# CIN recommender tower: layer 1's squares as split fp32r passes, with their own PSUM bank and per-group staging

### What does this kernel compute?

```python
e = stack([tbl_f[ids[:, f]] for f in range(32)], axis=1)        # [512, 32 fields, 32 dims], float32
x0, prev, outs = e, e, []
for W in (filter_0, filter_1):                                  # 1024 x 128 and 4096 x 128
    z = einsum('bhd,bmd->bhmd', x0, prev).reshape(b, h * m, d)  # products of fields, dim by dim
    cur = relu(einsum('bpd,pn->bnd', z, W[0]))
    prev = cur; outs.append(cur)
z = sum(concatenate(outs, axis=1), axis=-1)                     # [512, 256]
h = concatenate([z, dense_ctx], axis=1)                         # [512, 272]
h = maximum(h @ W_top1 + b_top1, 0); h = maximum(h @ W_top2 + b_top2, 0)
y = h @ W_top3
```

### Which lines change?

The squares are no longer kept in float32. ScalarE squares a pair sum in place in PSUM and copies it to an fp32r tile z_hi; VectorE subtracts that from the bank into z_lo; TensorE runs three fp32r passes (w0q_hi z_hi, w0q_lo z_hi, w0q_hi z_lo) in place of one float32 matmul, with w0q split once at the start. One PSUM bank, ps_u, serves all pair sums and transposes; ScalarE's product ring keeps three banks, and VectorE's goes from four to three. Rows are staged (high and low parts, tail products) for one group at a time, two groups ahead, in place of half a tile at a time. The order is by 16 steps of a group, each one ScalarE bank and one VectorE bank; layer 1 of the next group ends at step 13 of 16, in place of the third bank of the third dim. Features are folded per tile, the first three tiles' in the loop, in place of three tiles at once in the last group. Warm-up matmuls go from 28 to 16.

The diff, cut to its core:

```diff
-ACT_BANKS = (0, 2, 4, 6)
-DVE_BANKS = tuple(hq for hq in range(HQ) if hq not in ACT_BANKS)
...
-ACT_RING, DVE_RING, PROD_RING = 3, 4, 2 * ACT_C
-STT_N = DVE_N * H_BANK
+STEPS, STEPS_CHUNK = D_GROUP * HQ // 2, HQ // 2
+ACT_RING, DVE_RING, PROD_RING = 3, 3, 2 * STEPS_CHUNK
+STT_N = STEPS * H_BANK
 SUM_N = 2 * D_GROUP
-assert ACT_C == 4
-SUMS_AT = {(0, 1): 0, (0, 4): 1, (0, 7): 2, (1, 2): 3}
-TAIL_L1_AT = (0, 6)
-PAIRS_L1_AT = {(1, 0): 0, (1, 4): 1, (1, 7): 2, (2, 2): 3}
-TURN_AT = (2, 4)
-HIGH_AT, LOW_AT = (2, 6), (3, 0)
-PIECES = {0: (slice(0, 4), slice(4, 8), slice(8, DIM))} | {t: (slice(0, DIM // 2), slice(DIM // 2, DIM)) for t in range(1, TILES)}
-STAGE_GROUP, STAGE_PLACES = GROUPS_TILE - 2, ((0, 2), (1, 0))
-FIRST_GATHERS = 8
-WARM_UPS, WARM_AFTER = 28, 28
-LO_CHUNKS, LO_RING = 8, 4
+SUMS_AT = {0: 0, 3: 1, 6: 2, 9: 3}
+L1_AT = {4: 0, 7: 1, 10: 2, 13: 3}
+TURN_AT = 12
+X_HIGH_AT, T_HIGH_AT, HIGH_AT = 1, 4, 13
+TAIL_MADE_AT, X_LOW_AT, T_LOW_AT, LOW_AT, S1_AT = 1, 2, 5, 13, 15
+FINISH_AT = {7: 0, 8: 1, 10: 2}
+FOLD_AT = {4: 0, 11: 1, 12: 2, 14: 3}
+Z_LO_RING = 2
+FIRST_GATHERS = 12
+WARM_UPS, WARM_AFTER = 16, 28
+LO_CHUNKS, LO_RING = 8, 3
 EARLY = slice(0, TILES - 1)
...
-        xn = sb("xn", [P, 2, DIM, ROWS], f32r)
-        tail_raw = sb("tail_raw", [P, DIM, TAIL])
+        xn = sb("xn", [P, 2, D_GROUP, ROWS], f32r)
+        tail_raw = sb("tail_raw", [P, 2, D_GROUP, TAIL])
         xt = sb("xt", [P, 2, D_GROUP * P], f32r)
-        squares = sb("squares", [P, KQ, D_GROUP * P])
+        z_hi = sb("z_hi", [P, KQ, D_GROUP * P], f32r)
+        z_lo = sb("z_lo", [P, Z_LO_RING, D_GROUP * P], f32r)
         w0m = sb("w0m", [P, KQ, MAPS])
         w0m_b = sb("w0m_b", [P, KQ, MAPS])
-        w0q = sb("w0q", [P, KQ, MAPS])
+        w0q = w0m_b
+        w0q_hi = sb("w0q_hi", [P, KQ, MAPS], f32r)
+        w0q_lo = sb("w0q_lo", [P, KQ, MAPS], f32r)
...
-        ps_c1, ps_act, ps_dve = banks[0], banks[1:1 + ACT_RING], banks[1 + ACT_RING:]
+        ps_c1, ps_u, ps_act, ps_dve = banks[0], banks[1], banks[2:2 + ACT_RING], banks[2 + ACT_RING:]
...
+        def sums_bank(n, kq):
+            return ps_act[kq - 1] if n == 0 and kq else ps_u
...
             def turn(n):
-                bank = ring_bank("turn", n)
-                t, d0 = n // GROUPS_TILE, D_GROUP * (n % GROUPS_TILE)
-                pe.wait_ge(staged, 2 * (piece_of(n) + 1))
-                ring_free("turn", n)
+                pe.wait_ge(staged, 2 * (n + 1))
+                if n >= 1:
+                    pe.wait_ge(low_squared, KQ * n)
                 for c in range(D_GROUP):
-                    last = nc.tensor.transpose(bank[0:ROWS, c * P:(c + 1) * P].bitcast(f32r), xn[:, t % 2, d0 + c, :], ident_r[:, :])
+                    last = nc.tensor.transpose(ps_u[0:ROWS, c * P:(c + 1) * P].bitcast(f32r), xn[:, n % 2, c, :], ident_r[:, :])
                 last.then_inc(turned, 1)
-            def pair_sums(n, kq, bank):
+            def pair_sums(n, kq):
                 if kq == 0:
                     pe.wait_ge(evacuated, n + 1)
-                nc.tensor.matmul(bank[:, :], pick[0:ROWS, kq, :], xt[0:ROWS, n % 2, :], start=True, stop=True).then_inc(summed, 1)
+                elif n >= 1:
+                    pe.wait_ge(low_squared, KQ * n + kq)
+                nc.tensor.matmul(sums_bank(n, kq)[:, :], pick[0:ROWS, kq, :], xt[0:ROWS, n % 2, :],
+                                 start=True, stop=True).then_inc(summed, 1)
             def tail_layer1(n):
                 if n >= 1:
@@ -274,50 +245,50 @@
                 nc.tensor.matmul(ps_c1[:, :], w0t_r[0:ROWS, :], xt[0:ROWS, n % 2, :], start=True, stop=False)
             def pairs_layer1(n, kq):
-                pe.wait_ge(squared, KQ * n + kq + 1)
-                last = nc.tensor.matmul(ps_c1[:, :], w0q[:, kq, :], squares[:, kq, :], start=False, stop=kq == KQ - 1)
-                if kq == KQ - 1:
-                    last.then_inc(l1_done, 1)
+                low = z_lo[:, (KQ * n + kq) % Z_LO_RING, :]
+                pe.wait_ge(squared, 2 * (KQ * n + kq + 1))
+                nc.tensor.matmul(ps_c1[:, :], w0q_hi[:, kq, :], z_hi[:, kq, :], start=False, stop=False)
+                nc.tensor.matmul(ps_c1[:, :], w0q_lo[:, kq, :], z_hi[:, kq, :], start=False, stop=False)
+                pe.wait_ge(low_squared, KQ * n + kq + 1)
+                nc.tensor.matmul(ps_c1[:, :], w0q_hi[:, kq, :], low, start=False, stop=kq == KQ - 1).then_inc(l1_steps, 1)
+            def products_bank(g, s, hq, bank, full):
+                c = s // STEPS_CHUNK
+                hi, lo = (x[:, g % 2, c * P:(c + 1) * P] for x in (c1_hi, c1_lo))
+                cols = slice(hq * BANK, (hq + 1) * BANK)
+                nc.tensor.matmul(bank[:, :], hi, w1_hi[:, cols], start=True, stop=False)
+                nc.tensor.matmul(bank[:, :], hi, w1_lo[:, cols], start=False, stop=False)
+                if hq == 0 and s == 0:
+                    pe.wait_ge(lo_ready, g + 1)
+                nc.tensor.matmul(bank[:, :], lo, w1_hi[:, cols], start=False, stop=True).then_inc(full, 1)
             def group(g):
                 pe.wait_ge(hi_ready, g + 1)
-                for c in range(D_GROUP):
-                    hi, lo = (x[:, g % 2, c * P:(c + 1) * P] for x in (c1_hi, c1_lo))
-                    for hq in range(HQ):
-                        if g + 1 < GROUPS:
-                            if (c, hq) in SUMS_AT:
-                                kq = SUMS_AT[c, hq]
-                                ring_free("sums", KQ * (g + 1) + kq)
-                                pair_sums(g + 1, kq, ring_bank("sums", KQ * (g + 1) + kq))
-                            if (c, hq) == TAIL_L1_AT:
+                for s in range(STEPS):
+                    k, hq = STEPS * g + s, 2 * (s % STEPS_CHUNK)
+                    if k >= ACT_RING:
+                        pe.wait_ge(products, k + 1 - ACT_RING)
+                    products_bank(g, s, hq, ps_act[k % ACT_RING], act_full)
+                    if g + 1 < GROUPS:
+                        if s in SUMS_AT:
+                            pair_sums(g + 1, SUMS_AT[s])
+                        if s in L1_AT:
+                            if L1_AT[s] == 0:
                                 tail_layer1(g + 1)
...
+                            pairs_layer1(g + 1, L1_AT[s])
+                    if g + 2 < GROUPS and s == TURN_AT:
+                        turn(g + 2)
+                    if g == GROUPS - 1 and s == TURN_AT:
+                        turn_features(EARLY, ps_c1)
+                    if k >= DVE_RING:
+                        pe.wait_ge(stt_done, H_BANK * (k + 1 - DVE_RING))
+                    products_bank(g, s, hq + 1, ps_dve[k % DVE_RING], dve_full)
...
-                pair_sums(0, kq, ps_dve[kq])
+                pair_sums(0, kq)
             tail_layer1(0)
-            turn(1)
             for kq in range(KQ):
                 pairs_layer1(0, kq)
+            turn(1)
             for g in range(GROUPS):
...
+            def x_high_part(n):
+                t = n // GROUPS_TILE
+                if n == 0:
                     act.wait_ge(most_gathered, 16 * WARM_AFTER)
...
+                if n % GROUPS_TILE == 0:
+                    act.wait_ge(gathered[t], 16 * (FIELDS if t else FIELDS - WARM_AFTER))
+                if n >= 2:
+                    act.wait_ge(turned, n - 1)
+                nc.scalar.activation(xn[:, n % 2, :, X_HI], x_rows(n), ACT.Copy).then_inc(x_high, 1)
+            def tail_high_part(n):
+                act.wait_ge(tail_made, n + 1)
+                both = xn[:, n % 2, :, TAIL_AT:ROWS].rearrange("p d (r f) -> p d r f", f=TAIL)[:, :, 0:3:2, :]
+                raw = tail_raw[:, n % 2, :, :].unsqueeze(2).to_broadcast([P, D_GROUP, 2, TAIL])
+                nc.scalar.activation(both, raw, ACT.Copy).then_inc(tail_high, 1)
             def evacuate(n):
                 act.wait_ge(turned, n + 1)
-                nc.scalar.activation(xt[0:ROWS, n % 2, :], ring_bank("turn", n)[0:ROWS, :], ACT.Copy).then_inc(evacuated, 1)
-            def square(n, kq, bank):
-                act.wait_ge(summed, KQ * n + kq + 1)
-                nc.scalar.activation(squares[:, kq, :], bank[:, :], ACT.Square).then_inc(squared, 1)
+                nc.scalar.activation(xt[0:ROWS, n % 2, :], ps_u[0:ROWS, :], ACT.Copy).then_inc(evacuated, 1)
+            def square(n, kq):
+                k, bank = KQ * n + kq, sums_bank(n, kq)
+                act.wait_ge(summed, k + 1)
+                nc.scalar.activation(bank[:, :], bank[:, :], ACT.Square).then_inc(squared, 1)
+                act.wait_ge(squared, 2 * k + 1)
+                if n >= 1:
+                    act.wait_ge(l1_steps, KQ * (n - 1) + kq + 1)
+                nc.scalar.activation(z_hi[:, kq, :], bank[:, :], ACT.Copy).then_inc(squared, 1)
             def high_part(n):
...
+                    if g + 1 < GROUPS:
+                        if s in SUMS_AT:
+                            square(g + 1, SUMS_AT[s])
+                        if s == HIGH_AT:
```

(160 more changed lines are left out.)

136 lines of the change are left out of this document (21 added, 115 removed).

### What did one profiled run look like?

How to read it: one execution, slowest core, us unless ns; L and a number is a source line. 1 busy time by engine, 2 the same in 40 slices (tenths; PEclk the granted TensorE clock), 3 DMA queues, 4 the chain that set the end, 5 groups by cost and what they waited for, 6 DMA issues and landing times.

```text
span 960.9 us, 13378 instructions
## 1 busy us (share of the span) xinstructions
PE 905.2 (94%) x3752; PEld 688.6 (72%) x3752; DVE 746.5 (78%) x2281; ACT 699.0 (73%) x2295; POOL 706.6 (74%) x422
## 2 busy tenths in 40 slices
PE   1389999999999999999999999999999999999979
PEld 0257777776777777776777777776777777777755
DVE  4046988789878887789888777888988778877891
ACT  4067777778777777778877777777877777787752
POOL 6747888897888888887788888967566667667652
PEclk9999999999999999999999999999999999999989
DMA  6000000000000000000000000000000000000000
GB/s 171 13 6 4 4 4 4 4 4 2 3 4 3 3 3 3 4 3 3 3 3 4 2 4 4 3 2 0 2 1 1 0 1 1 1 1 1 1 1 0
DMA packets 9330, 6.81 MB, mean 7 GB/s; under 512 B 4279, under 2 KB 7959, under 8 KB 9256
## 3 DMA queue, kind: packets, MB, share of 16 engines
q0 software_dynamic: 4096, 2.11, 1.6%
q1 hardware_dynamic: 4002, 3.28, 1.3%
q10 hardware_dynamic: 1158, 0.57, 0.2%
HBM read 5.95 MB, written 0.00 MB: 6 GB/s over the span
## 4 chain that ended last, share of the span: by engine, by line
PE 89%; DVE 5%; POOL 3%; issue 2%; ACT 1%; DMA 1%
PE bank L310 24%; PE bank L311 23%; PE bank L314 23%; PE bank L278 11%; PE bank L269 3%; POOL sb_emb L208 3%; DVE sb_acc L620 1%; PE bank L263 1%; PE bank L378 1%; DVE sb_xn L552 1%; PE bank L346 1%; PE bank L274 1%; DVE sb_tail_raw L547 1%; PE bank L336 1%; PE bank L335 1%
## 5 line engine op out<-in xcount | busy, mean ns | idle before, releaser
L473 ACT ACTIVATE sb_prod<-bank,sb_emb 128x128 f32<-128x128 f32 x2048 | 584.1, 372 | 192.3 <-PE bank L314 184.4
L620 DVE SCALAR_TENSOR_TENSOR sb_acc<-bank,sb_emb,sb_acc 128x128 f32<-128x128 f32 x1792 | 500.0, 342 | 97.3 <-PE bank L314 96.6
L310 PE MATMUL bank<-sb_w_hi,sb_c_hi 128*128 128x512 f32 x1024 | 453.9, 443 | 8.2 <-ACT sb_prod L473 7.1
L219 POOL TENSOR_TENSOR sb_gpair<-sb_prod 128x1024 f32<-128x1024 f32 x128 | 313.4, 2448 | 194.9 <-ACT sb_prod L473 193.0
L314 PE MATMUL bank<-sb_w_hi,sb_c_lo 128*128 128x512 f32 x1024 | 402.7, 393 | 0.0
L311 PE MATMUL bank<-sb_w_lo,sb_c_hi 128*128 128x512 f32 x1024 | 402.7, 393 | 0.0
L310 PEld LDWEIGHTS bank<-sb_w_hi,sb_c_hi 128*128 128x128 f32 x1024 | 193.5, 189 | 78.8 <-ACT sb_prod L473 17.6
L311 PEld LDWEIGHTS bank<-sb_w_lo,sb_c_hi 128*128 128x128 f32 x1024 | 193.6, 189 | 65.4 <-issue 29.0
L314 PEld LDWEIGHTS bank<-sb_w_hi,sb_c_lo 128*128 128x128 f32 x1024 | 192.8, 188 | 42.8 <-DVE sb_c_lo L558 0.4
L222 POOL TENSOR_TENSOR sb_gsum<-sb_gpair 128x512 f32<-128x512 f32 x128 | 185.8, 1452 | 10.0
L208 POOL DMA_INDIRECT sb_emb<-tbl,sb_ids x128 | 128.5, 1004 | 28.1 <-issue 15.9
(11 more groups left out here) (69 smaller groups left out, 270.5 us busy)
## 6 DMA issues: line engine op xcount, KB each, us to landing
sb_emb<-tbl,sb_ids POOLq DMA_INDIRECT x128, 2.4
sb_wt<-W_top SPq DMA_DIRECT2D x2, 512.0 KB
sb_w0m<-w_a ACTq DMA_DIRECT2D x1, 256.0 KB
sb_w0m_b<-w_b ACTq DMA_DIRECT2D x1, 256.0 KB
sb_ids<-ids SPq DMA_DIRECT2D x1, 64.0 KB, 3.0
sb_wt_d<-W_top SPq DMA_DIRECT2D x1, 32.0 KB
sb_dense<-dense_ctx SPq DMA_DIRECT2D x1, 32.0 KB
sb_w0t<-w_a ACTq DMA_DIRECT2D x1, 24.0 KB
```

What stands on the lines that cost most here:

```text
L219: nc.gpsimd.tensor_tensor(out=gpair[:, :], in0=both[:, 0:2 * BANK], in1=both[:, 2 * BANK:4 * BANK], op=ALU.add).then_inc(sums, 1)
L310: nc.tensor.matmul(bank[:, :], hi, w1_hi[:, cols], start=True, stop=False)
L473: last_product = nc.scalar.activation(prod[:, k % PROD_RING, cols], bank[:, cols], ACT.Copy, scale=emb[:, t, h, d0 + c:d0 + c + 1])
L620: ins = nc.vector.scalar_tensor_tensor(out=half, in0=source, scalar=x_h, in1=half, op0=ALU.mult, op1=ALU.add)
```

### How fast was the old version?

| | before |
|---|---|
| median of 3 runs | 964.64 us (962.99 to 965.27) |
| profiled execution | 962.74 us, span 960.9 us |
| PE (TensorE matmul) busy | 905.2 us, 94% |
| VectorE busy | 746.5 us, 78% |
| ScalarE busy | 699.0 us, 73% |
| GpSimd busy | 706.6 us, 74% |
| mean granted TensorE clock | 0.996 of full speed |

### Faster or slower?

The kernel now needs 4.3% more time.

The kernel after takes 1006.6 us (median of 4 runs, 1003.33 to 1008.22) where the kernel before takes 964.8 us in the same runs: a ratio of 1.043 (95% interval 1.040 to 1.046), slower by 42 us. Predicted were 951 us, range 938 to 978, faster at 0.68.

What follows compares the result with a forecast made beforehand. TensorE was taken to bound the kernel where the change acts. From 964.6 us, 22 off for the squares, 3 added at the start, 1 off the end and 6 added for stalls gave 951 us, range 938 to 978.

Steps and rivals of the forecast that it cites:

- TensorE's saving, 22 us: TensorE's matmul of the squares: three single-rate passes at 0.69 us replace 0.86 us, saving 0.17 x 128 = 22 us.
- VectorE at 25.6 us a group, under TensorE's 26.5: Group loop: VectorE rises from 21.8 to 25.6 us a group, 97% busy, just within TensorE's 26.5 us.
- The term of the subtraction: VectorE in the group loop: 128 added subtractions of the squares at about 0.68 us each.
- The term of the staging: VectorE's staging, now in every group: (2.03 + 1.49) x 2 / 8 = 0.9 us, plus about 0.2 us for the tails' product.
- Instructions that the change did not touch: VectorE's existing work in the group loop, carried over from the profile before at 21.8 us a group.
- 6 us for stalls: Whole kernel: 6 us charged for stalls, with VectorE 97% busy and a ring of three banks.
- The strongest rival forecast, 980 us: VectorE waits 0.5 us at each of four low squares, needing 27.6 us a group: about 980 us; slower had 0.26.
- The first 3 us: Start: square, copy and subtraction stand in a row before the first group, about 3 us more.
- the end: Last group: folding features per tile takes about 1 us off the end.

### Why was the prediction wrong?

Forecast were 951 us, a gain of 14 us; measured were 1006.6 us, a loss of 42 us. The main cause is VectorE. The change made it the engine that sets the pace, and a large part of its new time is no work: instructions with two tensor inputs in SBUF that meet an add of GpSimd stand until the add has ended. With GpSimd's adds cut to a few elements, and nothing else changed in the loop, the kernel after went from 1006.6 to 914.8 us and the kernel before only from about 965 to 949.4 us. By VectorE's busy time in these four kernels, some 94 of the 171 us that the change added to it are such waiting, and some 77 us are there without the adds.

- **TensorE's saving, 22 us by 0.17 us for each of 128 squares: right.** It can be seen in two kernels in which TensorE is busy all the time and so sets the pace, whatever GpSimd does: 26.1 us a group with the split and small GpSimd adds, 26.9 us with float32 squares and the full adds. That is 0.8 us a group, or 26 us, near the forecast.
- **VectorE at 25.6 us a group, under TensorE's 26.5: this step failed.** It made TensorE set the pace and left VectorE just within it. The group took 29.0 us, and in a stretch of 168 us after the last gathers, with the clock full, VectorE was busy all the time. The term of the subtraction was right (0.68 us forecast, 0.676 measured, 86.5 us in all). The term of the staging was mis-sized: it scaled the durations of half-tile instructions down by their elements, (2.03 + 1.49) / 4 us and 0.2 us, about 1.1 us a group. Measured were (66.3 + 47.2 + 6.7) / 32 = 3.76 us, 2.7 us more. The 128x128 subtraction takes 0.39 us when GpSimd is quiet and 2.60 us in the median when it is not, and cutting it to a quarter of its elements left it at 2.57 us.
- **Instructions that the change did not touch were taken as constant: wrong.** The sum into s2 went from 26.3 to 51.3 us, or 0.8 us a group: 21 of its 28 instructions now end right behind a GpSimd add, where 5 did before, and with small adds all 28 together take 19.2 us. The profile before held the hint: its mean there was 939 ns where its median was 676 and its maximum 2828.
- **6 us for stalls: far too little, and of the wrong kind.** VectorE's time isn't a sum of fixed durations here. With the subtraction of the squares left out, 83.8 us of work went, four groups of instructions with two SBUF inputs (the staging's subtraction and product, and the two sums that close a group) grew by 47 us together, and the kernel still took 964.9 us with VectorE full.
- **The strongest rival forecast, 980 us, named the right engine and the wrong mechanism.** It had VectorE set the pace by waiting for ScalarE's square and copy, 0.5 us at each of four low squares. That wait came to 3.4 us in the whole kernel, and 980 us was too low.
- **The first 3 us, and the end.** The first group starts no later than before: the weights of its first product pass load at 57.3 us, against 58.5 us. Yet the term was near: the first low part starts at 57.3 us, and at 53.1 us in the kernel after with float32 squares, so the chain of square, copy and subtraction costs some 4 us, and the rest of the change gives back some 5 us. The end gains 11 us, not 1: from the last low part to the end 49.0 us against 59.9 us. Some 7 us of it are that TensorE no longer waits in the last group while three tiles are folded at once: 3.02 and 1.51 us of VectorE, then 4.6 us of passes 0.43 us apart in place of 0.23. The other 4 us were not taken apart.

The single PSUM bank adds to it but isn't the cause. In the kernel after TensorE waits 43.5 us for VectorE's subtraction to free it, behind a wait of 1.80 us its passes stand 0.43 us apart for 3 us, and VectorE then runs dry, 19.9 us in all on TensorE's products. The groups with gathers are the longer ones, (559.07 - 142.66) / 14 = 29.7 us against (845.20 - 705.26) / 5 = 28.0 us later on, where the clock is full and VectorE never idle. But with that bank and the ring of three kept, the kernel took 914.8 us with small GpSimd adds and 941.8 us without VectorE's staging. How much of the difference between 29.7 and 28.0 us is the clock, how much the bank and how much GpSimd's gathers was not taken apart.

The parts of the change don't add up one by one. Staging by the group, the bank of its own and the folds per tile, with float32 squares, took 940.1 us: a gain of 25 us, since VectorE had the slack (460 of 504 us busy). The split on top of that cost 66.5 us. Leaving out VectorE's staging with the split kept gave 941.8 us. So either could be borne alone, and both together fill VectorE. That is less than a test of the split with the staging of the kernel before, by half a tile at a time, which was not run.

The Trainium skill states the mechanism in "SBUF — State Buffer", section "Who interferes with whom": a VectorE instruction with two SBUF inputs contends with a GpSimd instruction that reads SBUF, for a shared port taken for the whole instruction, and one with at most one SBUF input outside the 2-port modes doesn't. The traces agree: in the kernel after the 29 long ones of the staging's 32 subtractions all end 0.17 to 0.18 us behind a GpSimd add, the 26 long ones of its 32 tail products 0.13 to 0.14 us, and the subtraction of the squares, with one input in PSUM, stays between 669 and 692 ns over 128 times. GpSimd stands for VectorE too: 52 of its 128 adds of 128x512 took 1.6 to 2.2 us in place of 1.3, and each of them ends 1.1 to 1.2 us behind one of the two sums that close a group; GpSimd, busy 71% of the time, has room for that. One input in SBUF was not enough to stay clear: the instruction that starts s2 (a tensor_scalar from SBUF to SBUF, four times) took 0.41 us twice, 1.94 and 2.45 us, and both long ones end 0.28 us behind an add.

### What carries over to other kernels?

Before giving work to an engine with slack, look at the spread of its instructions, not at their means: where the longest of one shape takes several times the shortest, look for what it waits for, and compare with the shortest, since the median may already hold the wait (here 0.37 us at best, 2.60 in the median and 2.63 at most). A wait that goes by the instruction and not by its elements is paid once for each piece into which the work is cut. In a kernel like this one, with GpSimd busy 71 to 74% of the time and the longer of its adds at 2.4 us, price each VectorE instruction with two SBUF inputs at up to one such add, whatever its size, and prefer forms with an input in PSUM. When two additions lean on the same engine's slack, measure them apart: here the new staging gained 25 us without the split, the split with no staging on VectorE gained 23 us, and together they moved the bottleneck.

### What did the runs show of the hardware?

- The VectorE subtraction of 128x128 elements took 0.37 us at best and 2.60 us in the median beside GpSimd adds of 2.41 us; of 128x32 elements, 0.20 and 2.57 us.
- Waits for GpSimd absorbed freed time: with 83.8 us less work for VectorE, its instructions with two SBUF inputs took 47 us more, and 27 of 28 sums into s2 met an add in place of 21.
- A float32 matmul of 512 columns held the chain for 0.86 us, three fp32r passes 0.69 us by the 0.23 us of one; per group of four such squares the difference came to 0.8 us.
- After TensorE's wait of 1.80 us its passes stood 0.24 us apart at first, and 0.43 us apart from 2 to 5 us later, at a granted clock of 0.50, before the full rate came back.
